# A sparse tile's second expert matrix: read by TensorE at a register's address instead of through the tile ring

## What was changed

The load into a ring slot copies only the first matrix (128 KB) of the tile's expert. TensorE reads the table itself, four entries at a time, divides each by the number of row tiles of the wave to get the expert, and gives the second matrix as the moving operand of tile_down straight from W12, at that address. A wait for the table is added before the first tile.

```diff
@@ tile_load (SyncE)
-                sp.dma_start(WST[w.tag][slot][:, :], W12[:, bass.DynSlice(row // w.jt, 1), :].rearrange("p e c -> p (e c)")
+                sp.dma_start(WST[w.tag][slot][:, 0:HID], W12[:, bass.DynSlice(row // w.jt, 1), 0:HID].rearrange("p e c -> p (e c)")
                              ).then_inc(TILE_IN[w.tag][slot], 16)
@@ TensorE
+            expert = {}
+
+            def tile_experts(w, n):
+
+                _, read = nc.values_load_multi_w_load_instructions(
+                    TABLE[0:1, n:min(n + READ, w.nt)], engines=[mybir.EngineType.PE], min_val=0, max_val=E * w.jt,
+                    skip_runtime_bounds_check_because="table() clamps every row number to 0..E * w.jt")
+                for k, row in enumerate(read):
+                    expert[w.tag, n + k] = row // w.jt
+
+            def down_weights(w, n, hh):
+
+                lo = HID + hh * D
+                return W12[:, bass.DynSlice(expert[w.tag, n], 1), lo:lo + D].rearrange("p e c -> p (e c)")
+
             def tile_up(w, n):
 
                 r = R[w.tag]
+                if n == 0:
+                    pe.wait_ge(r["table"], 1)
                 pe.wait_ge(r["tile_xt"], n + 1)
@@
             def tile_down(w, n):
 
                 r = R[w.tag]
+                if n % READ == 0:
+                    tile_experts(w, n)
                 pe.wait_ge(r["tile_sq"], n + 1)
@@
                 for hh in range(HALVES):
                     last = mm(banks[n % len(banks)][:, 0:D], TH[w.tag][n % 2][:, hh * P:(hh + 1) * P],
-                              WST[w.tag][n % IN_RING][:, HID + hh * D:HID + (hh + 1) * D], start=(hh == 0), stop=(hh == HALVES - 1))
+                              down_weights(w, n, hh), start=(hh == 0), stop=(hh == HALVES - 1))
                 last.then_inc(r["tile_down"], 1)
```

## What the kernel has to compute

```python
def ffn(x, Wg, W1, W2):              # E = 8 experts, D = 128, H = 256, the best 2 of 8 for each token
    probs = softmax(x @ Wg)
    top_w, top_i = top_k(probs, 2)
    top_w = top_w / (top_w.sum(-1) + 1e-8)
    combine = sum(one_hot(top_i, E) * top_w)
    h = square(relu(einsum('td,edh->teh', x, W1)))
    y = einsum('teh,ehd->ted', h, W2)
    return einsum('te,ted->td', combine, y)

x = x + attn_a(layernorm(x))
x = x + ffn(layernorm(x), Wg, W1, W2)
x = x + attn_b(layernorm(x))
x = x + ffn(layernorm(x), Wg, W1, W2)
```

## Baseline

| | before |
|---|---|
| median of 3 runs | 569.71 us (566.27 to 570.03) |
| profiled execution, its time / its span | 563.93 us / 562.1 us |
| granted TensorE clock, mean | 0.977 |
| TensorE matmul busy | 483.5 us (86%), 3754 instructions |
| TensorE weight load busy | 293.0 us (52%) |
| VectorE busy | 380.3 us (68%) |
| ScalarE busy | 350.7 us (62%) |
| GpSimd busy | 235.6 us (42%) |
| hardware DMA queue | 46976 packets, 44.52 MB, 24.3% of 16 engines |

### One profiled run, no edit

The page is one execution under the profiler, slowest core; times in us unless marked ns, Lnnn a source line. Parts: engine busy times, 40 slices in busy tenths (PEclk is TensorE's granted clock), DMA queues, the critical chain, the costliest instruction groups (busy, mean ns, idle before and its releaser), DMA issues.

```text
span 562.1 us, 12118 instructions
## 1 busy us (share of the span) xinstructions
PE 483.5 (86%) x3754; PEld 293.0 (52%) x3754; DVE 380.3 (68%) x1442; ACT 350.7 (62%) x835; POOL 235.6 (42%) x312
## 2 busy tenths in 40 slices
PE   7999899857737799998799988799998988889876
PEld 3577667646514454444345544354544533668665
DVE  4876886437867579897797778687888860325325
ACT  7577655765403776667666767567657556557643
POOL 3411164544565453223635064664352342455340
PEclk9999999998969799999999999999999998999999
DMA  7899012746030020000100001110010002755406
GB/s 239 295 359 296 2 43 73 252 171 233 17 87 10 16 73 6 17 13 17 62 17 16 16 8 67 23 37 26 18 29 23 25 28 71 261 187 200 142 15 187
DMA packets 52094, 51.65 MB, mean 92 GB/s; under 512 B 11811, under 2 KB 43689, under 8 KB 52032
## 3 DMA queue, kind: packets, MB, share of 16 engines
q1 hardware_dynamic: 46976, 44.52, 24.3%
q0 software_dynamic: 5056, 6.37, 4.2%
HBM read 12.11 MB, written 22.63 MB: 62 GB/s over the span
## 4 chain that ended last, share of the span: by engine, by line
PE 56%; DVE 20%; issue 12%; ACT 5%; DMA 2%; SPq 2%; another core or an unknown queue 2%; POOL 1%; DVEq 0%; ACTq 0%; POOLq 0%
PE BANK L1889 6%; PE BANK L1978 4%; PE BANK L1953 4%; PE BANK L2061 4%; PE BANK L1857 3%; PE BANK L1925 3%; PE BANK L1845 3%; PE BANK L1981 3%; PE BANK L1930 2%; PE BANK L1984 2%; DVE XN_c L1523 2%; PE BANK L2192 2%; PE BANK L1956 2%; PE BANK L1872 2%; PE BANK L1794 2%
## 5 line engine op out<-in xcount | busy, mean ns | idle before, releaser
L1166 ACT ACTIVATE PT<-BANK 128x256 f32<-128x256 f32 (+2 forms) x352 | 157.6, 492 | 96.6 <-PE BANK L1953 69.2
L746 POOL DMA_INDIRECT GOT<-kv_rows,CHOSEN x64 | 65.1, 1018 | 44.8 <-PE BANK L1953 24.0
L1523 DVE CUSTOM_DVE_ANT_0 XN_c<-BANK,BANDQ 128x384 f32<-128x384 f32 (+1 forms) x128 | 67.8, 530 | 13.4 <-PE BANK L1925 5.9
L1523 DVE CUSTOM_DVE_ANT_0 XN_a<-BANK,BANDQ 128x256 f32<-128x256 f32 (+1 forms) x128 | 56.6, 442 | 21.4 <-PE BANK L1925 17.6
L1528 DVE TENSOR_REDUCE QST<-BANK 128x4 f16<-128x512 f32 x64 | 44.2, 696 | 18.0 <-PE BANK L1930 13.5
L1978 PE MATMUL BANK<-PT,V 128*32 128x256 f32 (+1 forms) x512 | 48.8, 454 | 1.1 <-ACT PT L1166 1.0
L1889 PE MATMUL BANK<-XNT_ALL,W 128*128 128x512 f32 x96 | 45.3, 596 | 0.0
L798 POOL DMA_INDIRECT yt_late<-QKV,IDY_late x31 | 30.4, 981 | 33.9 <-DVE QKV L1388 25.1
L1948 PE MATMUL BANK<-BANDK,IDB 128*128 128x256 bf16 x128 | 35.8, 279 | 7.1 <-ACT PT L1166 4.4
L980 ACT ACTIVATE PT<-BANK 128x512 f32<-128x512 f32 x48 | 27.6, 598 | 22.8 <-PE BANK L1889 20.9
L766 POOL TENSOR_TENSOR SUM<-NRM 128x128 f32<-128x128 f32 x16 | 7.3, 459 | 80.1 <-DVE NRM L1544 80.0
(11 more groups left out here) (369 smaller groups left out, 1256.5 us busy)
## 6 DMA issues: line engine op xcount, KB each, us to landing
xs_late<-W SPq DMA_DIRECT2D x1, 6984.0 KB, 36.0
xs_early<-W SPq DMA_DIRECT2D x1, 4680.0 KB, 16.2
KZB<-W SPq DMA_DIRECT2D x16, 256.0 KB
KZC<-W SPq DMA_DIRECT2D x15, 256.0 KB
kv_rows<-KV SPq DMA_DIRECT2D x4, 768.0 KB
PT<-W SPq DMA_DIRECT2D x11, 256.0 KB
QKV<-xs_late SPq DMA_DIRECT2D x31, 72.0 KB
W<-w SPq DMA_DIRECT2D x2, 1024.0 KB, 7.7
```

What stands on the lines that cost most here:

```text
L746: nc.gpsimd.indirect_dma_start(GOT[g % 2][:, i, :], None, KV_ROWS[g // GROUPS][:, :], bass.IndirectOffsetOnAxis(ap=CHOSEN[:, c:c + 1], axi ...
L1166: nc.scalar.activation(PT[u % PT_RING][:, 0:w], P2_BANK[u % SCORE_RING][:, 0:w], ACT.Exp, scale=SCALE).then_inc(S["exp_done"], 1)
L1523: nc.vector.tensor_tensor_reduce(out=JUNK[v % 2][:, 0:n], in0=P1_BANK[v % SCORE_RING][:, 0:n], in1=BANDQ[:, off:off + n], scale=1.0, scala ...
```

## Expected

The prediction took TensorE to bound the late sparse-tile stage and VectorE's top-k steps the early one. Late 4 us + early 1 us - 1.5 us from halved loads = 3.5 us more, 573 us, range 566 to 581.

## On the chip

New time over old: 1.0033, so close to no change.

| | before | after |
|---|---|---|
| median | 566.64 us (562.94 to 570.03, 42 runs) | 568.64 us (566.28 to 575.25, 42 runs) |
| ratio after / before | | 1.0033, 95% interval 1.0020 to 1.0046 |
| span of the profiled execution | 562.1 us | 563.9 us |

The change costs 0.33%, or 1.9 us of 566.64 (1.1 to 2.6 by the interval). The three runs that the prediction started from lay high: their median was 569.71 us, that of 42 runs is 566.64 us.

The account below looks back on a forecast made before the run.

Parts of the forecast that it names:

- TensorE sets the end in the late stage, and sequencer work lands there: Late sparse-tile stage, 31 tiles: TensorE, busy for all of 510 to 520 us, sets the end, so added work shows.
- The late stage pays 3.5 to 4 us: half of 7.5: Late stage: reads and addresses cost 8 x 0.35 + 31 x 0.15 = 7.5 us, half hidden by queued matmuls.
- The halved loads give 1.5 us back, out of 4.7 us of waits for loads: TensorE's waits for loads, 4.0 us early and 0.7 us late: of 4.7 us, 1 to 2 come back.
- The early stage has slack, 1 us: Early stage: 6 x 0.35 + 23 x 0.15 = 5.5 us falls mostly into slack behind VectorE; 1 us counted.

## Looking back

### Why the prediction was wrong in size

The main cause of the measured outcome, 1.9 us slower: TensorE's sequencer now calculates an address before each of the two matmuls of every sparse tile, and the first calculation stands behind the wait for VectorE to empty the bank of the tile before, so that it isn't hidden when TensorE is really waiting there. That is so at nine of fifteen tiles in the steady part of the late stage (three blocks of five tiles and one expert, all at full clock). There the matmul began 0.28 to 0.44 us after VectorE was done, mostly 0.29, in all four kernels that have this calculation, and 0.12 us after in the four that don't, but for one tile with a long table read. The three blocks took 30.89 us before, 32.10 us with the change, 30.87 us with the halved loads but fixed addresses, 32.15 us with the registers but full loads, and 31.11 us with a register's address that was calculated only once for each wave.

- "TensorE sets the end in the late stage, and sequencer work lands there": right for the stage. From the first tile_up to the last tile_down it took 67.3 us before and 69.7 after, and 1.39 us of that lie between the first dense up matmuls (499.98 us before, 500.12 after) and the dense down ones that end the third block (539.24 and 540.77).
- "The late stage pays 3.5 to 4 us: half of 7.5": this is the step that failed, by its size. It had two parts. The eight table reads were put in at 8 x 0.35 = 2.8 us, and half of that was taken as visible. A read does take 0.34 us, but it stands before the wait and is nearly always hidden: with a read at each tile instead of each fourth, the late stage took 70.1 us, 0.4 more than the 69.7 us of the change, for 23 more reads. The calculations were put in at 31 x 0.15 = 4.7 us. There are two for each tile, with a median of 77 ns, 31 x 2 x 0.077 = 4.8 us, so that was right, and so was the half: in the blocks 15 tiles cost 1.21 us, 0.08 us a tile of 0.15. That the half came out is partly luck, because it isn't half of each calculation that is hidden. The first one, 0.10 us in its record, costs 0.17 us at nine tiles of fifteen and nothing at the others; the second, 0.05 us, costs nothing at almost all; and the waits for ScalarE take some back (0.98 us became 0.72). With the reads at nothing, an estimate for the late stage is 31 x 0.08 = 2.5 us.
- "The halved loads give 1.5 us back, out of 4.7 us of waits for loads": not seen, and this error went the other way and hid part of the first. The wait of 4.0 us in the early stage was 3.4 us with the change, 3.6 us with the halved loads alone and 3.7 us with the registers and full loads. It comes from the loads being held back behind the store of the key rows: SyncE waited 7.6 us for GpSimd's rows before it could issue that store at 121.38 us, and issued no load from 113.8 us on. The size of one load is at most a small part of it. The halved loads alone gave a ratio of 1.0013 (0.9978 to 1.0048): a gain of more than 0.22% is outside that interval.
- "The early stage has slack, 1 us": its tiles did take longer, from the first tile_up to the last tile_down 48.4 us before and 49.7 after. Over all profiles it was 47.7 to 48.4 us without a calculation behind the wait and 49.2 to 50.5 with one. How much of it reached the attention is open. VectorE's maxima for the attention went on at 163.38 us before and at 163.22 after. This moment was at 162.5 to 163.4 us in the five profiles without or with half of the calculations, and at 163.2 to 164.7 in the three with all of them, so the 1 us isn't refuted.
- The forecast of 573 us was 4.4 us above the measured 568.64. 3.1 us of that is the starting point: three runs had a median of 569.71 us, forty-two had 566.64.

What stays open: the 1.9 us of the medians can't be added up from one pair of profiles. In that pair the early tiles took 1.3 us more and the late stage 2.4 us more, and the stretch between them, where the change does nothing, 2.6 us less. Nor are the parts of the late stage all placed. The eleven tiles ahead of the dense part took 22.4 us before and 23.7 after, but 21.0 and 25.5 us in the two runs without calculations at each tile. In the run with 25.5 us part of it is the granted clock, 0.83 in 480 to 490 us and 0.88 in 490 to 500, where the profiles of before and after have 1.00.

### What to carry to other kernels

Work for a sequencer is priced by where it stands: before a wait it may be free, behind one that the engine really waits at it delays the next instruction by more than its own record (here by 0.17 us for a record of 0.10). So look for the address calculation that the build puts between the wait and the matmul, and see whether it can stand earlier or be done once.

Before a wait is named, check it against the program. The profile named the square here because it happened to end 0.01 us before the matmul; by the tile numbers it belonged to the next tile, and the gap to VectorE's instruction, the same 0.12 us at every waiting tile, was the one to trust.

Halving a copy is worth only the waits that it ends, and a wait that begins because the copy was issued late isn't one of them. Where whole times scatter by more than the effect, compare a gap that comes back at every tile, and the distance between two fixed points of a steady stage.

### What the runs showed of the hardware

A calculation is recorded with 51 to 109 ns, the first of a tile mostly with 97. Between the end of VectorE's instruction and the matmul's weight load it lengthened the gap by 0.17 us, from 0.12 to 0.29. So it delays the matmul by more than its record says. The page "Perfetto Trace Analysis" of the Trainium skill, in the section "Sequencer-only Instruction (DRAIN, etc)", says that the profiler reports only the execution of such an instruction, and neither its fetch nor its wait for a semaphore. This trace agrees as far as it goes: 0.17 us of delay against 0.10 us of record.

A matmul whose operand lies at a register's address is as fast as one at a fixed address: 275 ns in the median in all of these kernels, to 1 ns. Reading four table entries takes TensorE's sequencer 0.34 us in the median, reading one takes 0.30 us; single reads took up to 0.89 us.
